# Undivided products, waits at single matmuls and new task orders in a two-layer transformer kernel

**Profile.** One profiled execution on the slowest core, in us unless ns is written; L12 is line 12 of the kernel. 1 busy time (PEld: TensorE's weight loads), 2 busy tenths in 40 slices (PEclk: granted clock), 3 DMA queues, 4 the chain that ended last, 5 costly groups with the idle time before them and its releaser, 6 DMA issues.

```text
span 95.7 us, 2743 instructions; the slowest of 8 cores (94.3 to 96.0 us)
## 1 busy us (share of the span) xinstructions
PE 92.3 (96%) x1090; PEld 67.6 (71%) x1090; DVE 61.8 (65%) x214; ACT 55.7 (58%) x180; POOL 42.9 (45%) x46
## 2 busy tenths in 40 slices
PE   5999999999999999999999999999999999999990
PEld 5988786493489988675426267445988888899990
DVE  1330396879799632395968988859879778515331
ACT  5024779888976935000284076989698969618000
POOL 0000208986754442048552850885805957920000
PEclk9999988888888888888888888888888888888888
DMA  1999999998899500000029339917000000000001
GB/s 49 230 248 280 317 338 301 382 300 301 332 370 343 238 9 0 0 0 7 0 46 233 159 90 225 286 67 213 6 7 0 0 7 0 0 7 0 3 18 37
DMA packets 6156, 13.03 MB, mean 136 GB/s; under 512 B 512, under 2 KB 3328, under 8 KB 5760
## 3 DMA queue, kind: packets, MB, share of 16 engines
q1 hardware_dynamic: 6144, 12.87, 43.9%
HBM read 10.64 MB, written 1.18 MB: 124 GB/s over the span
## 4 chain that ended last, share of the span: by engine, by line
PE 96%; DVE 1%; issue 0%
PE ps L301 40%; PE ps L314 13%; PE ps L329 9%; PE ps L355 9%; PE ps L338 7%; PE ps L366 7%; PE ps L307 6%; PE ps L477 2%; PE ps L493 2%; DVE xn L721 0%; DVE ones L736 0%; DVE half_pow L735 0%
## 5 line engine op out<-in xcount | busy, mean ns | idle before, releaser
L820 POOL TENSOR_TENSOR prob<-prob,rinv 128x512 f32<-128x512 f32 x28 | 28.6, 1039 | 17.1 <-DVE rinv L638 16.9
L760 ACT ACTIVATE prob<-ps,nmax 128x256 f32<-128x256 f32 (+1 forms) x64 | 27.8, 457 | 5.4 <-DVE nmax L598 3.2
L301 PE MATMUL ps<-w,xT 128*64 128x512 f32 x64 | 18.7, 707 | 0.0
L760 ACT ACTIVATION_READ_ACCUMULATOR prob<-ps,nmax 128x1 f32 x64 | 13.8, 216 | 0.0
L314 PEld LDWEIGHTS ps<-x_ident,prob 64*128 64x128 f32 x224 | 8.8, 148 | 4.5 <-ACT prob L760 2.5
L730 DVE COPY probT<-ps 128x512 f32<-128x512 f32 x14 | 9.4, 685 | 4.0 <-PE ps L355 2.6
L598 DVE TENSOR_REDUCE nmax<-ps 128x2 f32<-128x512 f32 x16 | 10.7, 680 | 1.7 <-PE ps L329 1.6
L604 DVE CUSTOM_DVE_ANT_0 ps<-ps,mask 128x256 f32<-128x256 f32 (+1 forms) x32 | 10.4, 385 | 1.2 <-PE ps L338 1.2
L314 PE MATMUL ps<-x_ident,prob 64*128 64x64 f32 x224 | 10.0, 241 | 0.0
L329 PE MATMUL ps<-k,q 64*128 64x256 f32 x64 | 9.9, 447 | 0.0
L782 ACT ACTIVATE w<-ps 128x512 f32<-128x512 f32 x4 | 2.4, 598 | 12.1 <-PE ps L301 12.1
(11 more groups left out here) (98 smaller groups left out, 125.0 us busy)
## 6 DMA issues: line engine op xcount, KB each, us to landing
w<-in_w_dram SPq DMA_DIRECT2D x12, 256.0 KB, 7.2
we<-in_We_dram SPq DMA_DIRECT2D x1, 2048.0 KB, 16.1
we<-in_We_dram SPq DMA_DIRECT2D x2, 1024.0 KB, 19.4
k<-k SPq DMA_DIRECT2D x4, 256.0 KB, 3.6
v_by_token<-w SPq DMA_DIRECT2D x2, 512.0 KB, 4.8
v<-v_by_token SPq DMA_DIRECT2D x2, 512.0 KB, 4.2
w_out<-in_lin_dram SPq DMA_DIRECT2D x1, 512.0 KB, 7.8
cos_sin<-in_cos_sin_dram SPq DMA_DIRECT2D x1, 512.0 KB, 9.3
```

The source lines that it names most:

```text
L301: last = pe.matmul(o[half, :], a[:, half], b, start=start, stop=stop)
L760: ins = act.activation(p[:, cols], o[:, cols], ACT.Exp, bias=nm[:, i:i + 1], scale=1.0 if u in C_UNITS else -1.0, accum_out=rs[:, i:i + 1])
L820: ins = pool.tensor_tensor(p, p, rinv[:, u, b, 0:n].unsqueeze(2).broadcast_to([P, n, 512 // n]), ALU.mult)
```

**Starting point.**

- median time: 99.31 us (99.28 to 99.34, 2 runs)
- profiled execution: 99.09 us, span 95.7 us by the page's core
- TensorE busy (PE): 92.3 us, 96%
- weight loads (PEld): 67.6 us, 71%
- VectorE (DVE): 61.8 us, 65%
- ScalarE (ACT): 55.7 us, 58%
- GpSimd (POOL): 42.9 us, 45%

**Computes.**

```python
xn = layernorm(x)
q, k, v = xn @ query_mat, xn @ key_mat, xn @ value_mat          # 16 heads of 64
w = softmax(causal(q @ k.T * 64 ** 0.5))
x = x + (w @ v) @ linear_m1 + xn @ (ternary(weight) * alpha).T + bias
xn = layernorm(x)
q, k, v = [(xn @ w.T).reshape(16, 256, 64) for w in (wq, wk, wv)]   # plain reshape: a "head" is 16 tokens
q, k = rope(q), rope(k)
out = softmax(q @ k.T / 64 ** 0.5) @ v
attn = out.reshape(256, 1024) @ wo.T
# top-1 switch routing, 8 experts of 32 slots: softmax gate, argmax, running position, drop beyond 32
moe = combine(gelu(dispatch(xn) @ W1) @ W2)                     # 128 -> 512 -> 128 per expert
x = x + attn + moe
```

**Modification.**

`product` issues one matmul over all 128 output partitions. A helper `need` puts each wait ahead of the matmul that reads the data or fills the bank: the second bank of a pair, the second half of the probabilities and each copied part of a head group are waited for by themselves. The loads of the weights share fewer semaphores: pieces 2 and 3 of layer 0's queries and keys share one, its two pieces of values another, and all six pieces of layer 1 one, which is waited for in full. All four orders and the banks of the tasks are laid out anew. Most tasks stay where they were up to unit 9; from there the order of units 7, 9, 10, 12 and 13 and the engines of some copies (`Qc.1`, `oc.3`, `oc.12`, `oc.10`, `tc.9.0`) differ.

```diff
-            def product(o, a, b, start=True, stop=True):
-
-                for c in range(2):
-                    half = slice(c * HALF, (c + 1) * HALF)
-                    last = pe.matmul(o[half, :], a[:, half], b, start=start, stop=stop)
-                return last
...
+            def need(*names):
+
+                for name in latest_first(*names):
+                    if due(*name):
+                        pe.wait_ge(*signal(*name))
+
+            def need_load(s, count=16):
+
+                if fresh(s):
+                    pe.wait_ge(s, count)
+
+            def product(o, a, b, start=True, stop=True, needs=((), ())):
+
+                need(*needs[0], *needs[1])
+                return pe.matmul(o, a, b, start=start, stop=stop)
...
-            def turned(held, pieces):
+            def turned(held, pieces, needs, empty):
...
+                        need(*(needs[k] if half == 0 and k in needs else ()), *(empty[half] if k == 0 else ()))
...
-                for emptied in latest_first(*emptied_before(name)):
-                    if due(*emptied):
-                        pe.wait_ge(*signal(*emptied))
...
                 elif kind == "T":
                     u = args[0]
-                    for needed in latest_first(("nrm", u, 0), ("nrm", u, 1)):
-                        if due(*needed):
-                            pe.wait_ge(*signal(*needed))
-                    last = turned(held, [prob[:, u % N_PROB, b, c * P:(c + 1) * P] for b in range(2) for c in range(4)])
+                    last = turned(held, [prob[:, u % N_PROB, b, c * P:(c + 1) * P] for b in range(2) for c in range(4)],
+                                  {4 * b: [("nrm", u, b)] for b in range(2)}, empty)
                 elif kind == "PV":
...
                 elif kind in ("k", "q", "v"):
-                    for needed in latest_first(("xTc1", args[0], 0), ("xTc1", args[0], 1)):
-                        if due(*needed):
-                            pe.wait_ge(*signal(*needed))
                     piece = {"k": 0, "q": 2, "v": 4}[kind] + args[1]
-                    if fresh(w_loaded[1][piece]):
-                        pe.wait_ge(w_loaded[1][piece], 16)
-                    last = product(o[:, :], xT[1][:, tok], w1[:, piece, :])
+                    need_load(w1_loaded, 16 * NW)
+                    last = product(o[:, :], xT[1][:, tok], w1[:, piece, :], needs=([("xTc1", args[0], 0), *empty[0]], [("xTc1", args[0], 1)]))
...
-    S.8@41 S.6@07 dT@56 xe@2 S.7@35 hid.0@4 q.1.0@1 T.8@62 hid.1@7 T.6@05 S.9@13 tq.1@62 PV.8@0 PV.6@5 hT@24 S.13@70 S.10@53 T.7@64
-    eo@2 T.9@17 S.11@06 T.13@52 S.12@13 PV.9@7 PV.7@4 T.10@06 out1.0@7 PV.10@3 T.12@41 T.11@60 PV.13@3 PV.12@5 PV.11@2 comb@4 out1.1@1
+    S.8@31 S.6@70 dT@65 xe@2 S.7@45 hid.0@3 q.1.0@1 T.8@62 hid.1@7 T.6@05 S.9@14 PV.8@6 PV.6@2 tq.1@05 hT@36 T.7@72 S.13@54 S.10@03
+    eo@6 T.9@71 S.11@42 S.12@06 PV.7@3 PV.9@1 T.13@57 T.10@23 out1.0@6 PV.10@1 T.12@03 T.11@42 PV.13@1 PV.12@7 PV.11@5 comb@3 out1.1@0
```

More of the change, by code:

```diff
@@ L29 @@
 HALF = P // 2
-W0_BY_ACT = ()
 F32 = mybir.dt.float32
@@ L51 @@
-    eo@2 T.9@17 S.11@06 T.13@52 S.12@13 PV.9@7 PV.7@4 T.10@06 out1.0@7 PV.10@3 T.12@41 T.11@60 PV.13@3 PV.12@5 PV.11@2 comb@4 out1.1@1
+    V.1.1@6 T.0@52 S.5@07 T.1@43 PV.0@2 PV.2@5 PV.1@6 T.4@31 T.3@42 out0.0@5 T.5@60 PV.4@7 PV.3@3 xT1.0@24 PV.5@1 k.0.1@5 k.0.0@6
+    out0.1@0 q.0.1@7 q.0.0@3 v.0.1@2 tk.0@41 xT1.1@56 v.0.0@0 logit@7 k.1.1@2 tq.0@56 k.1.0@3 place@4 q.1.1@1 v.1.0@0 v.1.1@5 tk.1@62
+    S.8@31 S.6@70 dT@65 xe@2 S.7@45 hid.0@3 q.1.0@1 T.8@62 hid.1@7 T.6@05 S.9@14 PV.8@6 PV.6@2 tq.1@05 hT@36 T.7@72 S.13@54 S.10@03
@@ L58 @@
-    hTc.1 exp.9.0 exp.13.0 exp.13.1 exp.10.0 exp.10.1 tc.9.1 tc.7.1 exp.11.0 exp.11.1 exp.12.1 exp.12.0 tc.10.0 oc.10 tc.13.1 tc.12.1
-    tc.11.1 tc.11.0
+    sq0 xTc0.0 Qc.0 Kc.1 Kc.0 Qc.1 exp.2.0 exp.2.1 exp.3.0 exp.0.0 Qc.3 Kc.2 exp.0.1 Vc.0.1 exp.3.1 exp.1.0 exp.1.1 tc.2.0 exp.4.1
+    tc.0.0 Vc.1.1 exp.4.0 oc.0 oc.2 exp.5.0 exp.5.1 tc.3.1 tc.3.0 tc.4.1 tc.5.1 tc.5.0 oc.4 oc.3 xTc1.0.1 vc.0.1 xTc1.1.1 xTc1.1.0
+    kc.0.0 vc.0.0 rexp qc.0.1 qc.0.0 vc.1.0 vc.1.1 kc.1.0 kc.1.1 exp.8.0 exp.8.1 xec exp.6.1 exp.6.0 exp.7.1 exp.7.0 gelu.0 gelu.1
@@ L60 @@
+    exp.9.1 qc.1.0 hTc.1 exp.9.0 tc.7.1 exp.13.0 exp.10.0 exp.10.1 tc.9.1 exp.13.1 tc.9.0 exp.11.0 exp.12.1 exp.12.0 exp.11.1 tc.10.0
+    tc.13.1 tc.12.1 tc.11.1 tc.11.0 oc.12
 """
 DVE_ORDER = """
-    ln0 xn.0 xTc0.1 Qc.1 max.2.0 max.2.1 thr0 max.3.0 rec.2.0 max.0.0 thr1 Qc.2 rec.2.1 rec.3.0 max.0.1 Kc.3 rec.0.0 max.3.1 rec.0.1
+    ln0 xn.0 xTc0.1 max.2.0 max.2.1 thr0 max.3.0 rec.2.0 max.0.0 thr1 Qc.2 rec.2.1 rec.3.0 max.0.1 Kc.3 rec.0.0 max.3.1 rec.0.1
     max.1.0 max.1.1 rec.3.1 max.4.1 rec.1.0 Vc.1.0 Vc.0.0 rec.1.1 tc.2.1 tc.0.1 rec.4.1 max.4.0 tc.1.1 tc.1.0 rec.4.0 max.5.0 max.5.1
-    oc.1 rec.5.0 tc.4.0 rec.5.1 x1.0 xn.1 oc.3 xTc1.0.0 oc.5 rope.0.0.1 rope.0.0.0 x1.1 rope.1.0.1 xn.2 rope.1.0.0 kc.0.1 r0 r1
@@ L66 @@
[L66 to L69, removed]
+    oc.1 rec.5.0 tc.4.0 rec.5.1 x1.0 xn.1 xTc1.0.0 oc.5 rope.0.0.1 rope.0.0.0 x1.1 rope.1.0.1 xn.2 rope.1.0.0 kc.0.1 r0 r1 rope.0.1.1
@@ L70 @@
+    rope.0.1.0 rope.1.1.1 r2 r3 max.8.0 max.8.1 dTc.0 max.6.1 rec.8.0 dTc.1 rec.8.1 max.6.0 max.7.0 rec.6.1 max.7.1 rec.6.0 rope.1.1.0
+    tc.8.0 tc.8.1 tc.6.0 rec.7.1 rec.7.0 tc.6.1 max.9.1 oc.8 max.9.0 oc.6 qc.1.1 rec.9.1 hTc.0 tc.7.0 max.13.0 rec.9.0 max.10.0
+    max.10.1 rec.13.0 max.13.1 rec.10.0 ys rec.10.1 max.11.0 rec.13.1 max.12.1 max.12.0 rec.11.0 oc.7 max.11.1 rec.12.1 oc.9 tc.10.1
+    rec.12.0 rec.11.1 oc.10 tc.13.0 tc.12.0 oc.13 oc.11 moe y.0 y.1
 """
@@ L74 @@
     rs.2 rot.1.0.1 rot.1.0.0 rot.0.1.1 rot.0.1.0 rot.1.1.1 nrm.8.0 nrm.8.1 nrm.6.1 nrm.6.0 rot.1.1.0 nrm.7.1 nrm.7.0 nrm.9.1 nrm.9.0
-    nrm.13.0 nrm.13.1 nrm.10.0 nrm.10.1 nrm.11.0 nrm.11.1 nrm.12.1 nrm.12.0
+    nrm.13.0 nrm.10.0 nrm.10.1 nrm.13.1 nrm.11.0 nrm.12.1 nrm.12.0 nrm.11.1
 """
@@ L116, in emptied_by, with emptied @@
             "hT": ("hTc", n), "eo": ("ys",), "comb": ("moe",), "out1": ("y", *args)}[kind]
-def emptied_before(name):
+def emptied(name):
     rows = ORDER["pe"]
@@ L125, in emptied_before @@
         before = [(n, held.index(bank)) for n, held in rows[:i] if bank in held]
-        needed += [emptied_by(*before[-1])] if before else []
+        needed.append([emptied_by(*before[-1])] if before else [])
     return needed
@@ L206, in build @@
         x_loaded, mask_loaded, rope_loaded = [sem(n) for n in ("x_loaded", "mask_loaded", "rope_loaded")]
-        w_loaded = [[sem(f"w{l}_loaded{n}") for n in range(NW)] for l in range(2)]
+        q_and_k_loaded = [sem(f"q_and_k_loaded{n}") for n in range(3)]
+        v_loaded, w1_loaded = sem("v_loaded"), sem("w1_loaded")
         small_loaded, w_out_loaded, routing_loaded = sem("small_loaded"), [sem(f"w_out_loaded{n}") for n in range(2)], sem("routing_loaded")
@@ L256, in _ @@
             for n in range(NW):
-                if n not in W0_BY_ACT:
-                    sp.dma_start(w0[:, n, :], t_in["w0"][n]).then_inc(w_loaded[0][n], 16)
+                sp.dma_start(w0[:, n, :], t_in["w0"][n]).then_inc(q_and_k_loaded[min(n, 2)] if n < 4 else v_loaded, 16)
                 if n == 3:
@@ L263, in _ @@
             for n in range(NW):
-                sp.dma_start(w1[:, n, :], t_in["w1"][n]).then_inc(w_loaded[1][n], 16)
+                sp.dma_start(w1[:, n, :], t_in["w1"][n]).then_inc(w1_loaded, 16)
                 if n == 1:
@@ L270, in _ @@
                 sp.dma_start(we2[:, n * E // 2:(n + 1) * E // 2, :, :],
-                            t_in["We2"][:, n * E * FF // 2:(n + 1) * E * FF // 2].rearrange("p (e f d) -> p e f d", f=NF, d=C)).then_inc(we2_loaded, 16)
+                             t_in["We2"][:, n * E * FF // 2:(n + 1) * E * FF // 2].rearrange("p (e f d) -> p e f d", f=NF, d=C)).then_inc(we2_loaded, 16)
             sp.dma_start(w_out[1][:, :, :], t_in["wo"].rearrange("p (j z) -> p j z", z=C)).then_inc(w_out_loaded[1], 16)
@@ L313, in turned, with scores @@
                         rows = slice(half * HALF, (half + 1) * HALF)
+                        need(*(needs[k] if half == 0 and k in needs else ()), *(empty[half] if k == 0 else ()))
                         last = pe.transpose(banks[held[half]][:, k * HALF:(k + 1) * HALF], src[rows, :], ident[rows, rows])
                 return last
-            def scores(u, x_bank, y_bank):
-                two = (x_bank, y_bank)
+            def scores(u, held, empty):
                 if u in C_UNITS:
                     t, h = unit_of_layer1(u)
-                    for needed in latest_first(("qc", t, h // 4), ("kc", t, h // 4)):
-                        if due(*needed):
-                            pe.wait_ge(*signal(*needed))
-                    if fresh(k_crossed[t]):
-                        pe.wait_ge(k_crossed[t], 32)
+                    need(("qc", t, h // 4), *empty[0])
+                    need_load(k_crossed[t], 32)
@@ L326, in scores @@
                     for a in range(2):
                         for b in range(2):
```

(133 more changed lines are left out.)

8 lines of the change are left out of this document (removed).

**Estimate beforehand.** TensorE was taken to bound the kernel nearly everywhere. From 99.3 us, 0.5 for wide products, 0.3 for tiny ones and 0.5 for hidden stalls were taken off: 98.0 us, range 96.4 to 99.6 us.

**Outcome.** Slower: a run takes 4.6% more time than it did.

The kernel after takes 104.24 us at the median (104.07 to 104.39, 13 runs), the kernel before 99.31 us (98.61 to 100.65, 10 runs). The ratio is 1.0465, with a 95% interval of 1.0419 to 1.0511. In the profiled execution of 104.09 us the spans of six cores are 101.1 to 102.0 us; two cores ran at a granted clock of 0.981 and ended at 90.4 and 90.5 us, and are left out of what follows.

What follows compares the result with a forecast made beforehand.

Steps and rivals of the forecast that it cites:

- TensorE bounds the kernel; what shortens it is what TensorE spends beyond streaming: Nearly everywhere: the chain that ended last is 96% TensorE; only its time beyond streaming and hidden stalls can shorten the kernel.
- New orders and finer waits act on hidden stalls, 0.5 us gained: Stalls that the records hide, mostly behind running matmuls; finer waits and new orders were given 0.5 us.
- the idle time of weight loading: Before the transposes of probabilities between 60 and 82 us: 2.7 us idle, 1.5 us of it released by ScalarE.
- Undivided products save 0.5 us on the wide ones, as half the instructions go: At the 64 wide products of the changed helper: half as many instructions may save 0.5 us together.
- the halves already ran side by side: Column halves of products: three of 128x512 take 3.33 us, eight of 128x128 take 2.28 us, 0.285 us each.
- The 0.01 us for each of the 64 products: At the wide products: some 0.01 us saved on each by half as many instructions, 0.5 us together.
- The 0.452 us of the warm-up's products: The same full-array form in the warm-up: 12 products of 128 columns take 5.43 us, 0.452 us each.
- Tiny products save 0.3 us: At the tiny products of routing, two of 128x8 taking 0.40 us before: half as many instructions may save 0.3 us.
- The granted clock: Read as 0.8 from the first quarter on; no term in the sum for a change of it.

**Why the prediction was wrong.**

The forecast was 98.0 us, a gain of 1.3 us; the kernel takes 104.24 us, outside the range of 96.4 to 99.6 us.

The main cause of the measured outcome is the new order of the tasks. With all four orders put back to those of before, and all else of the change kept, the kernel took 100.11 us, so the orders cost 4.1 of the 4.9 us. Two exponentials stand too late in them. The scores of unit 11, one of the 14 units in which the attention scores are made, fill a bank that unit 13 held before, and ScalarE empties it only after unit 10's two exponentials and a copy of transposes that TensorE makes just ahead of those scores: TensorE idles 1.60 us. Moving that one exponential and its maximum ahead gave 101.55 us, 2.7 us back. Moving the second exponential of unit 11 ahead too, for which the transposes of unit 10 wait, gave 100.60 us, another 0.9 us.

The two causes don't add up exactly. With the products halved again and the new orders and finer waits kept, the kernel took 101.51 us: 2.7 us less than the kernel after, and 2.1 us more than the kernel before, which took 99.41 us beside it. With the undivided products alone it took 100.35 us, 0.9 us more. So the orders cost 2.1 to 4.1 us and the products 0.9 to 2.7 us, by what else is in the kernel; in each comparison the orders cost more.

Point by point:

- *TensorE bounds the kernel; what shortens it is what TensorE spends beyond streaming.* Right, and it cuts both ways: TensorE was busy 96% of the span, so every wait that a new order adds is added to the end. The forecast took this only as a chance to gain.
- *New orders and finer waits act on hidden stalls, 0.5 us gained.* This is the step that failed most: in place of a gain of 0.5 us the new orders cost 4.1 us. It rested on the idle time of weight loading, 2.7 us before the transposes of probabilities from 60 to 82 us, and never asked of the new order which bank each scores task takes, who held it last and where the emptying exponential stands. These tables are part of the change, and the chain can be read from them: `S.11@42` (scores of unit 11 into banks 4 and 2), `S.13@54` (unit 13 held bank 4 before), and ScalarE's `exp.10.0 exp.10.1 tc.9.1 exp.13.1`. The finer waits by themselves made no difference that can be told: 100.11 us with them and 100.35 us without, with ranges that overlap.
- *Undivided products save 0.5 us on the wide ones, as half the instructions go.* The sign was wrong. With this alone changed in the kernel before, the slowest core's span grew from 96.3 to 98.2 us. That the halves already ran side by side was right: before, from 40 to 60 us, the 44 records of halves of 512 columns lasted 706 ns each and took 12.8 us together. Eight whole products of 128 columns took 2.14 us from start to start or 0.268 us each (2.10 us in halves), and three of 512 columns 3.25 us against 3.27 us. The 0.01 us for each of the 64 products was the author's estimate; no run shows such a saving. The 0.452 us of the warm-up's products say little of this: the granted clock was 1.00 there (0 to 6.5 us) and 0.81 at the products of 0.268 us, and no run shows why the warm-up's took longer. What was missed is the entry into each run of products, mostly 0.05 to 0.07 us where matmuls on halves of the array come before or after. It is paid at each such entry, not at each product; what in the entry takes the time, no trace shows.
- *Tiny products save 0.3 us.* Wrong sign again: two products of 8 columns went from 0.24 to 0.44 us, and all of them together cost 0.6 us. A load of 128x128 weights for these products takes 0.22 us with the undivided products alone, and one of 128x64 took 0.16 us in the kernel before; whether the longer loads set the pace of so short matmuls, no run isolates. No run shows the saving of 0.3 us.
- *The granted clock.* The forecast read 0.8 from the first quarter on and had no term for a change of it. After the gap the granted clock fell from 0.81 to 0.50 on some cores, and the scores and products behind it took 3.03 and 2.97 us where cores that kept their clock took 2.39 and 2.33 us. With five useless matmuls in the gap no core fell and the kernel took 103.37 us, 0.9 us less. No run shows why the same gap spared some cores.

The sum by the slowest core's spans: 96.3 us before, +1.9 for the undivided products, -0.1 for the finer waits, +2.7 for the late exponential of unit 13 (0.9 of it the clock), +0.9 for that of unit 11, and 0.4 us of the orders that no run isolates: 102.1 us. Each term is the step from one kernel to the next in this row, and part of such a step can lie in the warm-up, whose length differs from core to core. The spans thus grew by 5.8 us and the time by 4.9 us. The difference lies outside the spans: the time is longer than the slowest span by 3.1 us at the median before (2.4 to 3.9 us) and by 2.1 us after. All six changed kernels show 2.1 us, those with the halved products and those with the old orders alike. What makes the kernel before differ there stays open; no run isolates it.

**What to carry to other kernels.**

Where one engine is busy for the whole span, read a new order for what it can add: for every task of that engine, name the buffer that it fills, the task that held it last, and where in the other engine's order the emptying stands. An idle gap on TensorE cost more than its length here: behind the gap of 1.6 us the granted clock fell from 0.81 to 0.50 on some cores, which cost up to 1.3 us more on them, and 0.9 us of the time. In this kernel a matmul over the full array was no faster than two concurrent halves of it (3.25 us against 3.27 us for three products of 512 columns), and among neighbours that use parts of the array it was dearer by the switch, mostly by 0.05 to 0.07 us; what had to be priced was switches and tiny products, not columns.

**What the runs showed of the hardware that was not expected.**

The same idle time, 1.60 us, lowered the granted clock on some cores and left it at 0.81 on others, in one and the same execution, and the cores that fell did so at different moments: core 5 stood at 0.74 from 80 to 82 us and at 0.50 from 82 to 84 us, core 0 already at 0.50 from 80 to 82 us. As the time is that of the slowest of eight cores, a fall on one of them is enough to lengthen it. In every execution of the kernel after the lowest mean clock of a core was 0.819 to 0.824; with the gap filled or removed none was below 0.83. One execution of the kernel before, of which no trace was kept, had two cores at 0.822 as well, though the kernel's kept trace shows no such gap; what happened there stays open.

Pairs of cores ran whole executions at a granted clock of 1.0 beside others at 0.83. In the profiled execution after, two cores had a mean of 0.981, as their clock fell too behind a gap of their own (1.69 and 1.68 us long; 0.72 in the mean from 70 to 76 us); they ended at 90.4 and 90.5 us and six at 101.1 to 102.0 us. Such cores never set the time: in the kernel after no core with a mean above 0.85 had a span over 94.8 us, and the longest span of an execution was 101.9 to 102.2 us.

```profile
core 2: 90.4 us, clock 0.981
core 3: 90.5 us, clock 0.981
core 4: 101.1 us, clock 0.835
core 5: 102.0 us, clock 0.824
```
